# Outputs of one attention among the score rounds of the next, and a bank pair given back between two maxima

**Trace summary.** How to read it: one execution, slowest core, us unless ns; L and a number is a source line. 1 busy time by engine, 2 the same in 40 slices (tenths; PEclk the granted TensorE clock), 3 DMA queues, 4 the chain that set the end, 5 groups by cost and what they waited for, 6 DMA issues and landing times.

```text
span 1291.7 us, 34601 instructions
## 1 busy us (share of the span) xinstructions
PE 1247.5 (97%) x14031; PEld 969.1 (75%) x14031; DVE 734.2 (57%) x1730; ACT 503.1 (39%) x1075; POOL 281.4 (22%) x382
## 2 busy tenths in 40 slices
PE   7999999999999999899989999999999899999996
PEld 5788777785667666666667999999999677777765
DVE  5666666666666676478764211111112656789987
ACT  2111111120555555556656323323332454444444
POOL 2000000101211111688844000000001000224532
PEclk9999999998999999899999999999999999999999
DMA  7212211101422221012201100000000000000002
GB/s 226 64 45 46 45 31 33 33 20 31 89 68 65 64 61 31 8 48 81 73 16 44 30 1 0 0 3 0 0 1 1 3 7 4 14 19 18 15 11 59
DMA packets 48480, 45.38 MB, mean 35 GB/s; under 512 B 15408, under 2 KB 44896, under 8 KB 48336
## 3 DMA queue, kind: packets, MB, share of 16 engines
q1 hardware_dynamic: 47824, 42.87, 12.7%
q10 hardware_dynamic: 512, 0.46, 0.1%
HBM read 39.44 MB, written 2.78 MB: 33 GB/s over the span
## 4 chain that ended last, share of the span: by engine, by line
PE 92%; issue 2%; DVE 2%; ACT 2%; DMA 1%; SPq 1%; POOL 0%; ACTq 0%; DVEq 0%
PE banks L323 51%; PE banks L831 6%; PE banks L809 4%; PE banks L996 4%; PE banks L316 3%; PE banks L1009 3%; PE banks L847 3%; PE banks L1058 3%; PE banks L970 3%; PE banks L660 2%; PE banks L618 2%; PE banks L1037 2%; ACT area L1571 1%; PE banks L1053 1%; PE banks L900 1%
## 5 line engine op out<-in xcount | busy, mean ns | idle before, releaser
L1856 DVE TENSOR_REDUCE Y_room<-banks 112x2 f32<-112x750 f32 x128 | 114.1, 934 | 46.9 <-PE banks L809 46.7
L2004 DVE TENSOR_REDUCE area<-banks 112x8 f32<-112x896 f32 x96 | 100.1, 1084 | 56.1 <-PE banks L996 56.1
L1571 ACT ACTIVATE area<-banks 112x896 f32<-112x896 f32 x96 | 82.8, 914 | 111.2 <-PE banks L1058 111.2
L323 PE MATMUL banks<-room,area 128*112 128x256 f32 (+1 forms) x384 | 118.9, 460 | 0.3 <-ACT Y_room L1448 0.3
L2136 DVE SCALAR_TENSOR_TENSOR X<-banks,area,X 128x192 f32 (+1 forms) x56 | 23.3, 417 | 160.4 <-PE banks L323 160.2
L1649 ACT ACTIVATE room<-banks 128x256 f32<-128x256 f32 x123 | 47.2, 384 | 166.0 <-PE banks L323 165.9
L323 PE MATMUL banks<-area,room 128*128 128x224 f32 x512 | 102.6, 360 | 0.6 <-ACT area L1415 0.6
L1458 ACT ACTIVATE area<-banks,Y_room 125x896 f32<-125x896 f32 x96 | 90.1, 1010 | 32.1 <-PE banks L831 31.4
L323 PE MATMUL banks<-room,l 128*128 128x256 f32 x448 | 99.5, 379 | 0.0
L323 PEld LDWEIGHTS banks<-area,room 128*128 128x128 f32 x512 | 97.1, 193 | 3.1 <-ACT area L1415 1.0
L1303 POOL TENSOR_TENSOR rstd<-mv,kcol 112x1 f32<-112x1 f32 x48 | 9.5, 197 | 400.3 <-DVE mv L1979 400.3
(11 more groups left out here) (237 smaller groups left out, 2419.2 us busy)
## 6 DMA issues: line engine op xcount, KB each, us to landing
area<-den_scratch SPq DMA_DIRECT2D x32, 224.0 KB, 3.6
Y_room<-in_ctx SPq DMA_DIRECT2D x16, 375.0 KB
area<-in_ctxT SPq DMA_DIRECT2D x64, 93.8 KB
area<-area SPq DMA_DIRECT2D x192, 2.6 KB
l<-in_l SPq DMA_DIRECT2D x2, 1024.0 KB, 5.4
room<-in_ctxT SPq DMA_DIRECT2D x16, 112.0 KB, 2.1
X<-in_x SPq DMA_DIRECT2D x1, 1568.0 KB, 17.8
out<-X SPq DMA_DIRECT2D x12, 112.0 KB, 2.0
```

The costliest lines, as they stand in the source:

```text
L323: last = nc.tensor.matmul(dst, a, w, start=(k == 0), stop=(k == len(lhs) - 1))
L1571: a_.activation(c_pT[:, i * 8 * S:(i + 1) * 8 * S].rearrange("p (j n) -> p j n", j=2), banks[0:S, 2 + 2 * i:4 + 2 * i, 0:4 * S], ACT.Exp). ...
L1856: v_.tensor_reduce(b_nb[u][:, 4 * a + k:4 * a + k + H + 1:H], banks[0:S, 2 * x:2 * x + 2, 0:SC], AX_X, ALU.max, negate=True).then_inc(Bs[" ...
L2004: v_.tensor_reduce(c_nb[:, 8 * i:8 * i + 8].rearrange("q (j n) -> q j n", j=2), banks[0:S, 2 + 2 * i:4 + 2 * i, 0:4 * S].rearrange("q j (n ...
```

**Starting point.**

| | before |
|---|---|
| median of three runs | 1294.95 us |
| profiled execution, its own time | 1293.48 us |
| its span | 1291.7 us |
| TensorE busy | 1247.5 us (97%) |
| VectorE busy | 734.2 us (57%) |
| ScalarE busy | 503.1 us (39%) |
| GpSimd busy | 281.4 us (22%) |
| mean granted TensorE clock | 0.991 |

**Task.**

```python
x = x + attn0(layernorm(x))            # linear attention, causal, 16 heads of 64; out @ Wo
x = x + xattn0(layernorm(x), ctx, mask)
# xattn0: 16 heads of 16, 375 keys a batch
energy = einsum('nqhd,nkhd->nhqk', q, k)            # masked
attn = softmax(energy / sqrt(256), axis=-1)
out = einsum('nhqk,nkhd->nqhd', attn, v) @ W_out.T
# then: ffn with four experts, a second attention, a local attention, a ternary layer
```

**Change tried.** On TensorE, `output_a(14)` moves from ahead of `weighted_a(15)` to behind the second round of scores. `output_a(15)` is cut into two halves of four matmuls, into bank 6 instead of 7: one ahead of `maxima_t(0, 0)` and one behind batch 1's first round. Its wait for ScalarE's copy of the maxima is gone. The dummy matmuls, 15 in five groups of 3, become a group of 4 and a group of 3. On VectorE, `residual_a(14)` moves behind four of batch 0's maxima, and `normalised(15)` ahead of the last two. Batch 1's first round takes the bank pairs that were used least recently instead of 0 and 1.

```diff
-                x, y = (0, 1) if b == 0 or (b, n) == (1, 0) else sorted(range(3), key=lambda i: since[i])[0:2]
+                x, y = (0, 1) if b == 0 else sorted(range(3), key=lambda i: since[i])[0:2]
...
-            def output_a(b):
...
-                products(pb[7][0:S, 0:D], [a_oT[:, m * S:(m + 1) * S] for m in range(8)],
-                         [wo0[:, m, :] for m in range(8)]).then_inc(A["wd"].sem, 1)
+            def output_a(b, lo=0, hi=8):
+
+                if lo == 0:
...
+                    if b == B - 1:
+                        pe.wait_ge(pre["b6"].sem, 1)
+                for m in range(lo, hi):
+                    last = T3.matmul(pb[6 if b == B - 1 else 7][0:S, 0:D], a_oT[:, m * S:(m + 1) * S], wo0[:, m, :], start=(m == 0), stop=(m == 7))
+                if hi == 8:
+                    last.then_inc(A["wd"].sem, 1)
...
             def phase_b(b, w, quarter):
+                if b == 1:
+                    output_a(B - 1, 0, 4)
+                    maxima_t(0, 0)
                 if on(b):
                     scores_b(b, 0, w, quarter)
                 if b == 1:
-                    maxima_t(0, 0)
-                    pe.wait_ge(Bs["me"].sem, Bs["me"].at(1))
-                    output_a(B - 1)
+                    output_a(B - 1, 4, 8)
...
-                if b == 0 and k > 1:
-                    pe.wait_ge(pre["b6"].sem, 1)
-                    keep_busy(6, 3)
-                if b == 1 and k < 2:
+                if (b, k) == (0, 3):
                     keep_busy(6, 3)
...
             scores_b(0, 0, 0, 0)
             sums_a(B - 1)
-            output_a(B - 2)
             weighted_a(B - 1)
             scores_b(0, 1, 0, 0)
+            output_a(B - 2)
+            scores_b(0, 2, 0, 0)
             queries_b(0)
-            scores_b(0, 2, 0, 0)
+            pe.wait_ge(pre["b6"].sem, 1)
+            keep_busy(6, 4)
             scores_b(0, 3, 0, 0)
...
             highest(0, 1, 0)
-            residual_a(B - 2)
             v_.memset(pb[6][:, 0:4 * S], 0.0).then_inc(pre["b6"].sem, 1)
             queries(0)
             highest(0, 2, 0)
             highest(0, 3, 0)
+            stats_of(Bs, 2, 1, 0)
+            residual_a(B - 2)
             highest(0, 4, 0)
             highest(0, 5, 0)
-            stats_of(Bs, 2, 1, 0)
+            normalised(B - 1)
             highest(0, 6, 0)
             highest(0, 7, 0)
-            normalised(B - 1)
```

More of the change, by code:

```diff
@@ L620, in weighted_a @@
                 last.then_inc(A["nd"].sem, 1)
-            def output_a(b):
[L624 to L628, removed]
-                products(pb[7][0:S, 0:D], [a_oT[:, m * S:(m + 1) * S] for m in range(8)],
-                         [wo0[:, m, :] for m in range(8)]).then_inc(A["wd"].sem, 1)
+            def output_a(b, lo=0, hi=8):
+                if lo == 0:
+                    pe.wait_ge(A["nm"].sem, A["nm"].at(2 * b + 2))
+                    pe.wait_ge(A["xu"].sem, A["xu"].at(b))
+                    pe.wait_ge(A["xte"].sem, A["xte"].at(min(b // 2 + 2, B // 2)))
+                    if b == 0:
+                        pe.wait_ge(ld["a3"].sem, 16)
+                    if b == B - 1:
[4 more added lines that the diff above has]
+                    last.then_inc(A["wd"].sem, 1)
             def phase_a(p):
@@ L1718, in residual_a @@
                 dve.wait_ge(A["xb"].sem, A["xb"].at(b + 1))
-                v_.tensor_tensor(xb_(b), xb_(b), pb[7][0:S, 0:D], ALU.add).then_inc(A["xu"].sem, 1)
+                v_.tensor_tensor(xb_(b), xb_(b), pb[6 if b == B - 1 else 7][0:S, 0:D], ALU.add).then_inc(A["xu"].sem, 1)
             def phase_a(p):
```

**Forecast.** TensorE was taken as the limit only in part, beside in-order waits, dummies and a low clock. About 6.5 us won at output 15, less a little passing on and up to 1 us for bank pairs, gave 1289.4 us, range 1286.6 to 1292.9.

**After the run.** Run time stayed within half a per cent, down by 0.49%.

| | before | after |
|---|---|---|
| median of five runs each | 1294.03 us | 1287.81 us |
| lowest to highest | 1292.82 to 1295.39 | 1287.16 to 1289.75 |
| profiled execution / its span | 1293.48 / 1291.7 us | 1287.16 / 1285.4 us |
| TensorE busy | 1247.5 us (97%) | 1241.7 us (97%) |
| mean granted clock | 0.991 | 0.995 |

The ratio after to before is 0.9951, with a 95% interval of 0.9940 to 0.9962: faster by 0.49%, some 6.3 us.

A forecast was written before the change was run, and what follows sets the result against it.

The forecast's parts named there:

- Output 15 was to end: Last output of the first attention on TensorE: end at about 312.6 us instead of 319.1, about 6.5 us won.
- The steps on the way: TensorE before output 15, at full clock: round 1 ends at 299.8 us, output 14 at 303.5, last dummies about 307.7.
- GpSimd's memset and copy: Chain after output 15's residual: keeps 4.3 us, first exp at about 318 us, weighted values some 6 us sooner.
- The new rotation of bank pairs: At the attention's end: may take back up to 1 us of the gain.
- The count of dummies: Dummy matmuls among the score rounds: cut from 15 to 7, about 0.26 us each at full clock.
- The full clock: TensorE from the first scores to output 15's end: times reckoned at full clock; before, mean 0.67 in 310 to 320 us.
- strongest danger: Clock falls as before and stays low longer, stretching 13 us of matmuls: about 1299 us; chance of slower 0.08.
- the 6.5 us: Gain claimed at the end of output 15 on TensorE, all to pass on, less a little.

The follow-up runs named there:

- the first part of the change alone: Kernel before with only output 14 behind the second score round, its residual behind four maxima and the first dummies regrouped; output 15 left whole: 1291.38 us, ratio 0.9977.

**Why the prediction was right.**

The time. The forecast was 1289.4 us, 1286.6 to 1292.9, and a chance of 0.77 of faster by over 0.2%; measured were 1287.81 us against 1294.03, ratio 0.9951 (0.9940 to 0.9962). The forecast was a gain of 5.6 us on the 1294.95 us then known; measured were some 6.3.

The main cause. TensorE's path from the first score round of the second attention to its first weighted values became 6.0 us shorter (36.02 to 30.03 us in the profiled executions); behind it the kernel is unchanged to half a microsecond. In these executions a little over half of that is the clock, which fell to half speed before and stayed full after, and the rest is the order. Outputs 14 and 15 below are the last two outputs of the first attention, `output_a(14)` and `output_a(15)`:

- The clock, 2.6 us. With only output 14, its residual and the first dummies rearranged as in the change, the kernel took 1291.38 us (ratio 0.9977, 0.9967 to 0.9986). From the end of batch 0's fourth round it runs the same instructions as the kernel before, and takes 19.20 us for them at a clock of 1.00 where the kernel before took 21.79 at 0.50 for most of the first 8 us. Output 15 alone takes 3.71 us in the one and 4.91 in the other. This is read from the fastest of its ten executions; by the ratio of all its runs this part of the change is worth 3.0 us, where the profiled pair shows 3.95, so the clock's usual share may be smaller.
- The second part's order, 2.05 us (19.20 us with output 14 moved alone, 17.15 in the changed kernel, both at full clock): output 15 on both sides of the transpose, its input normalised between two maxima, the next batch's first round in other bank pairs, without the wait of 0.43 us for maxima that it has with output 14 moved alone, and two groups of dummies (0.78 us each) gone with the wait for ScalarE's copy (0.34 us). What each of these is worth by itself was not measured.
- The first four rounds, 1.36 us (14.23 before, 12.87 with output 14 moved alone), clock and order mixed. The old order with four more dummies in its waits there, still at full clock, took 13.52 us for them; by that some 0.7 us of the 1.36 are the clock's.

Each part of the change depends on the other. With output 14 put back ahead of the rounds, 1292.17 us were measured (ratio 0.9982, 0.9969 to 0.9995), and with the normalising put back behind the last maxima 1293.53 (0.9992, 0.9983 to 1.0002). The two losses, about 4 and 5 us by the ratios, are together more than the whole gain. In the profiled execution of either kernel TensorE has a longer wait (1.06 and 2.24 us) and matmuls behind it run at the low clock. With output 14 put back the clock was low once ahead of that wait too, and three of its ten runs took under 1290 us, so how much of the 4 us is the move's alone stays open.

Point by point:

- Output 15 was to end at about 312.6 us instead of 319.1: it ended at 312.95. The steps on the way (second round at 299.8, output 14 at 303.5, dummies at 307.7) came 0.6 to 0.7 us late each, 0.12 of it because the first round began that much later in this execution.
- GpSimd's memset and copy behind the last residual were to keep their length and set the first exp at about 318 us: it began at 318.01, and the weighted values 5.87 us sooner than before, where some 6 were forecast. From the memset to the exp it is 4.21 us in both kernels; the residual ahead of the memset began 0.37 us after output 15's end, behind other work of VectorE, and 0.04 us after it before.
- The new rotation of bank pairs was to take back up to 1 us at the end of that attention. It took back nothing that the trace shows: what follows the weighted values took 960.56 us, 960.99 before.
- The count of dummies was wrong. The prediction says from 15 to 7; the kernel before has 12. The forecast times were summed from the new order itself, so the number didn't enter them.
- The full clock was assumed. The prediction reckoned "at full clock" and named a fall as its strongest danger, but gave no row for why the clock should hold, and did not say how much of the 6.5 us was the clock's. As far as the prediction's own reasons go, that this came true was luck: without any dummies the changed order took 1288.86 us (ratio 0.9952), and in its profiled execution the clock fell twice (half of output 15 took 3.43 us instead of 1.89). The longer stay at the low clock that the prediction priced at 1299 us was seen in none of the changed kernel's five runs.

What held the clock is not shown. In the kernel before it fell near 306.5 us, after 5 us of score rounds, queries and one group of dummies, with no wait over 0.53 us among them. With those two waits filled by dummies, and a new one of 0.24 us behind the fourth round, it fell near 310 us, and the kernel took 1293.44 us. With 3.62 us of extra unread matmuls of output 14's shape between the rounds, and the dummies of the old order, it fell near 312.6 us, and the kernel took 1294.89 us: ratio 1.0002 (0.9990 to 1.0013). With output 14 itself moved there and dummies behind it, it didn't fall in the profiled execution, though TensorE waited 0.43 and 0.34 us there; with output 14 there and no dummies it fell near 308 us. So in these executions neither the dummies nor a block of f32 matmuls, nor the two together in the old order, were enough for the full clock. Each is one execution, and the clock of one kernel differs from execution to execution, so a part of this may be chance.

The Trainium skill, page "TensorE: Matmul & The Clock Gate", section "What's actually happening", has a gate that follows how busy the engine has been recently, with two levels, 1.2 and 2.4 GHz; the trace agrees on the levels, with 0.50 and 1.00 of full speed. The Trainium skill, the same page, section "A second HAM failure mode: psum-queue depth-cycling", tells of a kernel in which frequent short idle gaps between groups of matmuls made the clock go up and down. The kernel before looks like that, with waits of 0.53 and 0.34 us ahead of the fall. But with output 14 moved alone TensorE was busy for 15.22 of the 16 us from 300 to 316 at a clock of 1.00, and with the waits filled by dummies for 15.27 at 0.82, so here the idle time does not tell the two apart.

**What to carry to other kernels.**

A stretch in which TensorE is busy all the time may be at half its speed, as from 308 to 312 us in the kernel before (busy for 4.00 us at a clock of 0.50): read the granted clock in slices of 2 us, and compare the length of one and the same matmul group, before reckoning with waits. Work that has to be done anyway is worth more in such a stretch than dummies, as it fills the wait and leaves its old place: the first part of the change alone took 1291.38 us, the old order with more dummies 1293.44. When work is moved ahead of a transpose that others wait for, its own input has to be moved ahead as well, or the new wait takes the gain back: with the normalising left behind the last maxima the kernel took 1293.53 us.

**What the runs showed of the hardware that was not expected.**

- The clock fell with TensorE nearly always busy: in 300 to 316 us the kernel before is busy for 14.79 us at a mean clock of 0.70, and the kernel with output 14 moved alone for 15.22 us at 1.00.
- 3.62 us of added work on the engine that bounds the kernel cost nothing measurable in the time of the whole kernel (1294.89 us against 1295.20 for the kernel before beside it); in the two profiled executions the stretch with it was 1.3 us longer.
- One kernel can differ from run to run nearly as much as the change is worth: with output 14 put back ten runs lie between 1288.94 and 1294.91 us; the three under 1290 us have a mean clock of 0.995 to 0.997, the five over 1292.2 us one of 0.989 to 0.991.
- The clock is low in other places too, and not in every execution: near 540 us for some 10 us in the profiled executions of the kernel before and of the changed one, and nowhere in that of the kernel with output 14 moved alone. It costs little there: behind the first weighted values these three have 960.99, 960.56 and 960.13 us left.
